# Adding the residual rows to the FFN output on TensorE instead of VectorE

**Profile.** One profiled execution on the slowest core, in us unless ns is written; L12 is line 12 of the kernel. 1 busy time (PEld: TensorE's weight loads), 2 busy tenths in 40 slices (PEclk: granted clock), 3 DMA queues, 4 the chain that ended last, 5 costly groups with the idle time before them and its releaser, 6 DMA issues.

```text
span 2502.3 us, 36164 instructions
## 1 busy us (share of the span) xinstructions
PE 2208.8 (88%) x11624; PEld 1597.5 (64%) x11624; DVE 2246.7 (90%) x2039; ACT 1644.8 (66%) x4323; POOL 1731.4 (69%) x1578
## 2 busy tenths in 40 slices
PE   4889999946699898989898999898998989898999
PEld 1566666645475767676666767585757676666756
DVE  2888889879999999999999999999999999999940
ACT  2666667745676767676776667676767676766632
POOL 0000000067889999999999998989999999999932
PEclk9899999965798999999999999999999999999999
DMA  4232333231222212131313131222212131313000
GB/s 135 68 124 89 97 120 94 92 143 43 84 70 64 95 47 92 48 102 34 102 38 110 39 102 51 85 68 72 89 55 89 51 102 35 102 34 114 22 13 13
DMA packets 90194, 189.35 MB, mean 76 GB/s; under 512 B 12236, under 2 KB 45644, under 8 KB 89532
## 3 DMA queue, kind: packets, MB, share of 16 engines
q1 hardware_dynamic: 58940, 136.66, 16.8%
q0 software_dynamic: 9216, 25.17, 4.4%
q10 hardware_dynamic: 21888, 25.69, 3.0%
HBM read 143.75 MB, written 43.50 MB: 75 GB/s over the span
## 4 chain that ended last, share of the span: by engine, by line
DVE 40%; PE 21%; POOL 20%; issue 15%; DMA 2%; ACT 1%; DVEq 0%; SPq 0%; POOLq 0%; ACTq 0%
DVE psum L1109 31%; POOL work L569 14%; PE psum L631 9%; DVE work L1120 5%; PE psum L646 3%; PE psum L653 3%; POOL work L552 2%; PE psum L728 2%; PE psum L722 2%; POOL work L555 1%; DMA work<-token_r,work 1%; PE psum L710 1%; DVE work L1076 1%; PE psum L620 1%; POOL work L536 1%
## 5 line engine op out<-in xcount | busy, mean ns | idle before, releaser
L569 POOL TENSOR_TENSOR work<-work 128x1024 f32<-128x1024 f32 x512 | 1226.5, 2400 | 36.5 <-DVE psum L1109 35.8
L1109 DVE TENSOR_TENSOR_SCAN psum<-psum,work 128x1024 f32<-128x1024 f32 x512 | 1171.4, 2288 | 11.7 <-POOL work L569 11.7
L949 ACT ACTIVATE psum<-work,small 128x255 f32<-128x255 f32 x2048 | 845.7, 458 | 0.0
L750 PE MATMUL psum<-ident,work 128*128 128x128 f32 x4096 | 595.3, 293 | 203.9 <-DVE work L1120 203.8
L750 PEld LDWEIGHTS psum<-ident,work 128*128 128x128 f32 x4096 | 497.3, 150 | 389.1 <-DVE work L1120 233.2
L1120 DVE TENSOR_TENSOR work<-psum,work 128x1024 f32<-128x1024 f32 x512 | 625.3, 1221 | 42.4 <-DVE psum L1109 0.5
L722 PE MATMUL psum<-work,ffw 128*128 128x256 f32 x2816 | 650.1, 379 | 0.8 <-ACT work L899 0.8
L722 PEld LDWEIGHTS psum<-work,ffw 128*128 128x128 f32 x2816 | 516.2, 190 | 67.2 <-issue 6.7
L536 POOL TENSOR_TENSOR work<-work 128x512 f32<-128x512 f32 x64 | 82.1, 1283 | 502.0 <-DMA work<-chan 502.0
L870 ACT ACTIVATE small<-psum 128x4 f32<-128x4 f32 x448 | 77.4, 173 | 446.8 <-DVE work L1120 445.8
L728 PE MATMUL psum<-ffw,work 128*128 128x512 f32 x704 | 323.4, 593 | 0.0
(11 more groups left out here) (94 smaller groups left out, 1502.1 us busy)
## 6 DMA issues: line engine op xcount, KB each, us to landing
work<-bc SPq DMA_DIRECT2D x128, 512.0 KB, 4.7
work<-chan SPq DMA_DIRECT2D x64, 512.0 KB, 3.4
chan<-work ACTq DMA_DIRECT2D x16, 1024.0 KB, 6.7
chan<-work SPq DMA_DIRECT2D x16, 1024.0 KB, 6.8
work<-widx SPq DMA_DIRECT2D x33, 256.0 KB, 2.7
out<-work ACTq DMA_DIRECT2D x32, 256.0 KB, 2.0
work<-in_wT SPq DMA_DIRECT2D x1, 4096.0 KB, 13.5
work<-ids_a SPq DMA_DIRECT2D x9, 257.5 KB, 8.0
```

What stands on the lines that cost most here:

```text
L569: ins = nc.gpsimd.tensor_tensor(dbu[at % ND], dtu[pair % 2][:, e % 2, :].rearrange("p (a t) -> p a t", a=1).broadcast_to([P, QN, TB]), b_r ...
L750: mm = nc.tensor.matmul(p_yt[:, e % 2, b2, :], hc[at % NG][:, i, P * b2:P * b2 + P], ident[:], is_transpose=True, start=(q % QP == 0 and i ...
L949: nc.scalar.activation(hq[at % 2][:, i, 1:TB], tiles[pair % 2][:, e % 2, 0, 1:TB], ACT.Exp, scale=a_neg[:, n:n + 1]).then_inc(da_ready, 1)
L1109: nc.vector.tensor_tensor_scan(h, h, dbu[at % ND].rearrange("p i t -> p (i t)"), 0.0, ALU.mult, ALU.add).then_inc(scanned, 1)
```

**Old kernel.**

| quantity | value |
|---|---|
| time, median of 3 runs | 2504.29 us |
| profiled execution: time, span | 2504.09 us, 2502.3 us |
| busy share of the span | PE 88%, PEld 64%, DVE 90%, ACT 66%, POOL 69% |
| chain that ended last, by engine | DVE 40%, PE 21%, POOL 20%, issue 15% |
| all idle time of DVE before its scan, ended by POOL (L569) | 11.7 us |
| all idle time of POOL before L569, ended by the scan | 35.8 us |
| the step "out" on DVE (L1096) | 32 times, 673 ns; 4 waits for "dn", 68.6 us in all |
| a copy of a 128x512 bank by ACT (L890), 1400 to 2300 us | 576 ns mean |
| idle time of PE before L750 ended by DVE, 1400 to 2300 us | 70.6 us |

**Task.**

```python
h = softmax(table)[x]
h = h + attn(layernorm(h))       # per step: state = dA * state + (dt*u) * B ; y = sum(state * C) + D*u
h = h + ffn(layernorm(h))        # the change acts on this "h +"

def ffn(x):
    gate, up = x @ lut[gate_idx].T, x @ lut[up_idx].T
    return (silu(gate) * up) @ lut[down_idx].T
```

**Patch.** The product "dn" gets a twelfth piece for each 128 tokens: a matmul with the identity as weights and the residual rows as the moving operand, accumulated in the same bank. ScalarE copies the bank out over the residual rows, one slot later than VectorE's sum stood. VectorE's sum is gone. The plan is built with 12 pieces instead of 11, so all that follows in it moves.

```diff
@@ plan()
-            pieces += [("dn", k - 2, tb, n) for tb in range(TBB) for n in range(OT)]
+            pieces += [("dn", k - 2, tb, n) for tb in range(TBB) for n in range(OT + 1)]
...
-            dve.put(s + 2, "out", c, n)
+            act.put(s + 3, "out", c, n)
             act.put(s + 5, "store", c, n)
...
-PARTS = {"op": ET, "dn": OT, "gu": 4}
+PARTS = {"op": ET, "dn": OT + 1, "gu": 4}
@@ banks()
-                 "dn": when(DVE_PLAN, "out"), "yb": when(ACT_PLAN, "ygc")}
+                 "dn": when(ACT_PLAN, "out"), "yb": when(ACT_PLAN, "ygc")}
@@ TensorE, step()
                 elif name == "dn":
                     o = piece
-                    if n == 0:
-                        pe.wait_ge(mid_ready, OT * c + o + 1)
-                    mm = nc.tensor.matmul(bank, mid[:, o, P * n:P * n + P], ffw[:, 2 * OT + o, :],
-                                          start=(o == 0), stop=(o == OT - 1))
+                    if o == OT:
+                        pe.wait_ge(h2_ready[n], 16 * (c + 1))
+                        mm = nc.tensor.matmul(bank, ident[:], h2[c % 2][:, n, :], start=False, stop=True)
+                    else:
+                        if n == 0:
+                            pe.wait_ge(mid_ready, OT * c + o + 1)
+                        mm = nc.tensor.matmul(bank, mid[:, o, P * n:P * n + P], ffw[:, 2 * OT + o, :],
+                                              start=(o == 0), stop=False)
@@ ScalarE, step()
+                elif name == "out":
+                    act.wait_ge(filled, FILLED["dn", c, n])
+                    nc.scalar.activation(h2[c % 2][:, n, :], shared[BANK["dn", c, n]], ACT.Copy).then_inc(osb_ready, 1)
@@ VectorE, step()
-                elif name == "out":
-                    dve.wait_ge(filled, FILLED["dn", c, n])
-                    rows_out = h2[c % 2][:, n, :]
-                    nc.vector.tensor_tensor(rows_out, rows_out, shared[BANK["dn", c, n]], ALU.add
-                                            ).then_inc(osb_ready, 1)
```

**Outcome.** Run time stayed within half a per cent, up by 0.35%.

The changed kernel takes 2513.97 us (median of 7 runs, 2511.27 to 2516.32) against 2505.32 us before (median of 7, 2503.29 to 2506.53). The ratio is 1.0035, 95% interval 1.0024 to 1.0047: slower by about a third of a per cent, where 2499.6 us was forecast. The profiled execution took 2513.67 us with a span of 2511.9 us, 9.6 us more than before.

A forecast was written before the change was run, and what follows sets the result against it. VectorE was taken to set the pace mostly while scans run, TensorE alone after the last scan. From 2504.3 us, minus 8 us for sums removed, plus 3.3 us in the tail, gave 2499.6 us, range 2494 to 2507 us.

The forecast's parts named there:

- A sum costs 0.39 us, not its 0.67 us: Scan stage: taking a 0.67 us sum off VectorE saves only 0.39 us; 28 sums, at most 10.9 us.
- The discount to three quarters: Scan stage: where GpSimd's `dbu` sets the pace a shorter VectorE brings nothing, so about 8 us of 10.9 us counted.
- Four pieces of 0.86 us lengthen the end by about 3.3 us: After the last scan: four more pieces add 3.4 us on TensorE, ScalarE's copy for VectorE's gives back 0.1 us.
- TensorE's two pieces more per chunk fit into its idle time: Scan stage: the added 1.7 us per chunk fits TensorE's idle time ended by VectorE, some 9 us a chunk.
- The way named for a slower end: ScalarE's copy waits between decays, delaying gate-and-up copies and `mid` tiles: 0.4 us per sum, about 2508 us; slower 0.18.

**Why the prediction was wrong.**

The main cause of the measured outcome: the change adds two pieces per chunk of 256 tokens to a static order of work, 32 slots to a chunk, so that most of the gate-and-up matmuls behind them, and with them ScalarE's copy of the first gate-and-up bank, come a slot later. GpSimd waits for that copy before its first `mid` tile, the FFN's inner product, and then works almost without a pause until the next chunk's eighth slot. So it arrives late there, in one chunk that was followed by 1.3 us, and VectorE waits for its `dbu` products, the inputs of the scans, and for the gather of the residual rows: 17.1 us over the run. With only the plan changed and no work added, the kernel before took 2522.81 us instead of 2503.04 us; with the work added and the old plan kept it took 2495.82 us, and with work and new plan, but the first gate-and-up copy of each chunk one slot earlier again, 2494.53 us.

Point by point:

- "A sum costs 0.39 us, not its 0.67 us": right. All 28 slots that lost a sum became 0.38 us shorter, 10.7 us in all. The discount to three quarters for stretches paced by GpSimd was wrong in its form: GpSimd's stretch lies at the start of a chunk, not where the sums stand. VectorE was pacing at every sum; what was lost to GpSimd was lost in other slots.
- "Four pieces of 0.86 us lengthen the end by about 3.3 us": nearly right. Each piece took 0.86 us, as the chain of waits of the changed kernel shows (the identity matmuls are L728, two to a piece):

```profile
2448.65 0.44 PE psum L714 x4
2449.09 0.86 PE psum L728 x2
2449.95 38.14 PE psum L722 x176
2488.09 9.44 PE psum L732 x22
2497.53 0.86 PE psum L728 x2
2498.39 9.44 PE psum L732 x22
2507.83 0.87 PE psum L728 x2
2508.73 0.60 ACT work L929
```

  From the last scan's start to the end it came to 2.5 us. A wait for ScalarE that stood before the gate-and-up matmuls in the end stage before is now covered by the added matmul:

```profile
2441.16 0.61 ACT work L899
2441.77 0.14 issue
2441.91 38.23 PE psum L722 x176
```

  Four times 0.86 us less this 0.75 us, and less 0.09 us for ScalarE's copy in place of the last sum, is 2.6 us.
- "TensorE's two pieces more per chunk fit into its idle time": this is the step that failed. The engine's time was there, and it waits for VectorE in the scan stage nearly as much as before (112.5 us against 121.3 us from 790 to 2400 us). But the pieces are issued in a fixed order at a fixed rate per slot, so two pieces more move what stands behind them by two thirds of a slot (2 / 2.9), in whole slots by one for 7 of the 11 gate-and-up copies of a chunk, however idle the engine is. That move cost 17.1 us, and the sum had nothing for it. The sum priced the work and not the place.
- The way named for a slower end, a copy on ScalarE that delays the gate-and-up copies and then GpSimd's `mid` tiles, had the right path and the wrong start of it. The added copy was harmless: with it and the old plan the kernel took 2495.82 us against 2503.04 us before. The price given, 0.4 us for each of the 28 sums, came to 0.61 us. At that price the named way reached only 2508 us, short of what was measured; a result slower by over 0.2% had been given 0.18.
- The signs were there before: GpSimd held 20% of the chain, it was busy for 92% of the time from 900 to 2400 us, and of the 58 us of waits that the profile lists for it from 790 to 2400 us half (29.2 us) were for ScalarE's gate-and-up copies. An engine with so little slack passes on what its producer loses.

The Trainium skill, "Perfetto Trace Analysis", section "Identifying the Most-Contended Engine", calls the most-contended engine the one with the highest occupancy and says to optimize it first. By that rule VectorE, 90% busy, was the right engine to relieve. Here the trace agrees only in part: relieving it gave 10.7 us, and the change still lost 8.65 us because an engine at 69% of the span (92% from 900 to 2400 us, where VectorE had 97%) set the pace in one stretch of 11 of the 16 chunks.

**What to carry to other kernels.**

In a kernel whose engines follow a static interleaved plan, added work can cost more by its place than by its time: list which steps move when the plan is rebuilt, and price the move at the engine that has the least idle time, not at the one that does the work. To take work in without moving the rest, attach it to a piece that exists (here the twelfth matmul behind the eleventh, 2495.82 us), or move the one step that gates the tight engine (2494.53 us); the kernel before took 2503.04 us beside both. Test such a change by halves, plan without work and work without plan; the two answers have opposite signs here (2522.81 us and 2495.82 us).

**What the runs showed that was not expected.**

- Removing one of these VectorE sums pays only what is not hidden between the scan ahead of it and the product behind it: a sum of 0.67 us costs 0.38 us alone in its slot, and 0.60 us where another VectorE step already fills the gap between the scan and the product.
- A wait that the profile names after a DMA can belong to the engine that issues it: issue to use was 5.04 us before and 5.14 us after, but the issue stood 1.3 us later in the chunk. With the gather issued one slot earlier in the changed kernel the wait of 1.46 us was gone, and it took 2501.04 us.
- Moving one ScalarE step per chunk one slot forward was worth 17 to 19 us, with no instruction added or removed: 2494.53 us against 2513.97 us, or 8.5 us under the kernel before that ran beside it instead of 8.65 us over.
